# The context comes transposed, its features by two array halves, and its pieces are dealt by chunk: none in the first, 14 beside the output product

**Trace summary.** One profiled execution on the slowest core, in us unless ns is written; L12 is line 12 of the kernel. 1 busy time (PEld: TensorE's weight loads), 2 busy tenths in 40 slices (PEclk: granted clock), 3 DMA queues, 4 the chain that ended last, 5 costly groups with the idle time before them and its releaser, 6 DMA issues. The chain is left out here.

```text
span 1042.6 us, 17988 instructions; the slowest of 8 cores (1020.3 to 1042.6 us)
## 1 busy us (share of the span) xinstructions
PE 853.4 (82%) x6228; PEld 710.0 (68%) x6228; DVE 659.2 (63%) x2219; ACT 324.2 (31%) x858; POOL 547.8 (53%) x936
## 2 busy tenths in 40 slices
PE   4888878868987988679789886589998995778897
PEld 3777757757886886569678774477767874355683
DVE  1776777766777677668869988647656567114221
ACT  2343342332433344225233432133223321021110
POOL 3247576756566665657657768627565654000000
PEclk9997988786999899789889997689999996689899
DMA  7865445562685766266747631832221025058000
GB/s 184 234 196 152 77 155 103 100 156 76 205 150 153 145 157 155 58 180 140 201 109 173 177 90 31 219 136 63 84 83 56 29 70 184 1 169 306 1 1 20
DMA packets 47433, 129.68 MB, mean 124 GB/s; under 512 B 13104, under 2 KB 15216, under 8 KB 45680
## 3 DMA queue, kind: packets, MB, share of 16 engines
q1 hardware_dynamic: 44500, 125.45, 45.3%
q10 hardware_dynamic: 2844, 3.09, 1.0%
HBM read 126.45 MB, written 2.29 MB: 123 GB/s over the span
## 5 line engine op out<-in xcount | busy, mean ns | idle before, releaser
L1352 POOL TENSOR_TENSOR gs<-gs,D 128x336 f32<-128x336 f32 (+3 forms) x128 | 130.0, 1036 | 58.5 <-DMA gs<-packed_rows 57.1
L1595 DVE TENSOR_TENSOR tmp<-gs,ec 128x240 f32<-128x240 f32 (+7 forms) x480 | 121.9, 254 | 44.9 <-POOL gs L1352 29.8
L1598 DVE TENSOR_TENSOR ec<-ec,tmp 128x240 f32<-128x240 f32 (+7 forms) x480 | 128.7, 268 | 16.6
L1273 POOL TENSOR_TENSOR D<-D,A 128x32 f32<-128x32 f32 (+6 forms) x224 | 100.6, 449 | 15.8
L769 PE MATMUL qkvb<-xnT,wt 128*128 128x131 f32 x576 | 84.8, 303 | 10.8 <-DVE z L1476 8.9
L769 PE MATMUL ag<-xnT,wt 128*128 128x128 f32 x672 | 91.4, 286 | 0.0
L769 PE MATMUL yacc<-xnT,wt 128*128 128x131 f32 x576 | 81.5, 295 | 10.3 <-DVE z L1476 10.1
L769 PEld LDWEIGHTS qkvb<-xnT,wt 128*128 128x128 f32 x576 | 79.7, 215 | 14.3 <-issue 11.8
L769 PEld LDWEIGHTS ag<-xnT,wt 128*128 128x128 f32 x672 | 85.1, 200 | 2.2 <-issue 0.5
L769 PEld LDWEIGHTS yacc<-xnT,wt 128*128 128x128 f32 x576 | 76.5, 208 | 13.5 <-issue 12.3
L1395 POOL TENSOR_TENSOR mL<-mL,mask 128x256 f32<-128x256 f32 (+2 forms) x48 | 31.0, 653 | 103.2 <-ACT mL L1209 103.0
(11 more groups left out here) (235 smaller groups left out, 1742.6 us busy)
## 6 DMA issues: line engine op xcount, KB each, us to landing
wt<-in_wall SPq DMA_DIRECT2D x56, 512.0 KB, 5.5
wt<-in_wall SPq DMA_DIRECT2D x32, 768.0 KB, 6.3
gs<-packed_rows SPq DMA_DIRECT2D x32, 576.0 KB, 5.3
gs<-packed_rows SPq DMA_DIRECT2D x28, 280.0 KB, 5.8
wt<-in_wall SPq DMA_DIRECT2D x24, 256.0 KB, 5.6
Wgu<-in_wgu SPq DMA_DIRECT2D x2, 2816.0 KB, 26.0
bbc<-beta_rows SPq DMA_DIRECT2D x4, 1024.0 KB, 6.1
W<-in_w SPq DMA_DIRECT2D x3, 1024.0 KB, 11.6
```

The lines of the kernel that those rows point to most:

```text
L1273: mul = lambda out, x0, x1: chain.link(nc.gpsimd.tensor_tensor(out, x0, x1, ALU.mult))
L1352: nc.gpsimd.tensor_tensor(g, g, view(D, N % 2 * ROWS + ROW_AT[t0], [1, n], [0, qw]), ALU.mult).then_inc(dg_ready, 1)
L1595: chain.link(tt(tm, view(gs, N % NSLOT * 2 * ROWS + QW * ROW_AT[t], [QW * ROW(t), NH], [1, wd]), view(ec, e0, [QW * CH, NH], [0, wd]), ALU ...
L1598: ins = tt(rest, rest, tm, ALU.subtract)
```

**Old kernel.**

| what | value |
|---|---|
| time, median of 3 runs | 1038.56 us (1036.26 to 1038.94) |
| the profiled execution, its own time | 1044.31 us |
| its span on the slowest core (core 6) | 1042.6 us |
| spans of the eight cores | 1020.3 to 1042.6 us |
| mean granted TensorE clock, by core | 0.889 to 0.901 |
| TensorE busy | 853.4 us, 82% of the span |
| VectorE / GpSimd / ScalarE busy | 659.2 / 547.8 / 324.2 us |
| 660 to 680 us: TensorE busy, DMA share | 10.25 of 20 us, 1.01 |
| 740 to 780 us: TensorE busy | 39.04 of 40 us |

**Task.**

```python
k = heads(ctx, Wk, bk)                       # (1024, 512) @ (512, 512), 16 heads of 32
v = heads(ctx, Wv, bv)
k_prime = relu(einsum('bhnd,fd->bhnf', k, Wkf))      # 64 features per head
k_prime = k_prime * attention_mask[:, None, :, None]
kv    = einsum('bhnf,bhne->bhfe', k_prime, v)        # summed over the 1024 rows
k_sum = sum(k_prime, axis=2)
```

**Patch.** The host hands each tile of the context over with its features on the partitions, so the tile's transposes and ScalarE's copy of them go, and four tiles have a buffer instead of two; tile 0 is loaded first, tiles 1 to 3 behind the two weight matrices. The features of a tile are made as before by products with a block-diagonal weight, but the block covers two heads instead of four: the matmuls take 64 partitions and 128 columns each, alternate between the upper and the lower half of the array, and write two banks. The second feature piece is empty. The pieces are 64 in all, and their number per chunk is given by a table: groups (0,5,5,5), (3,4,4,3), (5,5,5,5), (5,5,5,5).

```diff
+CONTEXT_STEPS = ((0, 5, 5, 5), (3, 4, 4, 3), (5, 5, 5, 5), (5, 5, 5, 5))
...
-        return int(kind == "step" and slot[2] < 5)
+        return int(kind == "step" and slot[2] < CONTEXT_STEPS[g][slot[1]])
...
-CONTEXT = [("cT", 0, 0)]
+CONTEXT = []
 for _st in range(NST):
-    CONTEXT += [("cT", _st + 1, 0)] if _st + 1 < NST else []
...
+def context_banks(name):
+
+    kind, st, i = name
+    if kind == "kf":
+        return [] if i else [("kf", st, 0), ("kf", st, 1)]
+    return [] if kind == "kv" else [name]
...
-                    for st in range(2):
-                        sp.dma_start(sh.cx[:, st, :], ctx_in[st * P:(st + 1) * P, :]).then_inc(cx_in[st], 16)
+                    sp.dma_start(sh.ctxT[:, 0], ctx_in[0]).then_inc(cx_in[0], 16)
                     sp.dma_start(sh.WK, w6[W_KEY]).then_inc(ctx_loaded, 16)
                     sp.dma_start(sh.WV, w6[W_VALUE]).then_inc(ctx_loaded, 16)
+                    for st in range(1, NCX):
+                        sp.dma_start(sh.ctxT[:, st], ctx_in[st]).then_inc(cx_in[st], 16)
...
+                    if kind == "kf":
+                        if i:
+                            return
+
+                        emptied(("k", st, 1))
+                        outs = [bank(("kf", st, r)) for r in range(2)]
+                        for c in range(KT):
+                            for r in range(2):
+                                rows = slice(r * 2 * XD, (r + 1) * 2 * XD)
+                                last = mm(outs[r][:, c * P:(c + 1) * P], sh.kX[rows, b, c, :], sh.featk[rows, :], start=True, stop=True)
+                                if c == KT - 1:
+                                    last.then_inc(work_full, 1)
+                        return
...
-                    if kind == "cT":
-                        pe.wait_ge(cx_in[b], 16 * (st // 2 + 1))
-                        for k in range(KT):
-                            last = nc.tensor.transpose(out[:, k * P:(k + 1) * P], sh.cx[:, b, k * P:(k + 1) * P], ident[:])
...
-                    else:
-                        if i == 0:
-                            emptied(("k", st, 1))
-                        for c in range(2):
-                            last = mm(out[:, c * 4 * XF:(c + 1) * 4 * XF], sh.kX[:, b, 2 * i + c, :], sh.featk, start=True, stop=True)
...
-                    if kind == "cT":
-                        last = nc.scalar.activation(sh.ctxT[:, b], src.rearrange("p (k t) -> p k t", k=KT), ACT.Copy)
...
-            "ctx": a["ctx_2048"][b],
+            "ctx": a["ctx_2048"][b].reshape(NST, P, KT, P).transpose(0, 3, 2, 1),
```

More of the change, by code:

```diff
@@ L249, in ring_items @@
             if not more:
-                items += [(CONTEXT[t], "A") for t in ticks_of(g, slot, more) if t < len(CONTEXT) and CONTEXT[t][0] != "kv"]
+                items += [(name, "A") for t in ticks_of(g, slot, more) if t < len(CONTEXT) for name in context_banks(CONTEXT[t])]
     for part in range(NORM_PARTS):
@@ L295, in link @@
         self.eng.wait_ge(self.sem, self.mark(ins))
+NCX = 4
 class Shared:
@@ L316, in __init__ @@
         self.kp = view(self.kbq, 0, [XH * XF, 2], [1, XH * XF])
-        self.cx = view(self.kbq, 2 * XH * XF, [HID, 2], [1, HID])
-        self.ctxT = view(self.kbq, 2 * XH * XF + 2 * HID, [KT * P, 2], [P, KT], [1, P])
+        self.ctxT = view(self.kbq, 2 * XH * XF, [KT * P, NCX], [P, KT], [1, P])
         self.kX = view(self.A, 0, [KT * P, 2], [P, KT], [1, P])
@@ L321, in __init__ @@
         self.vext = view(self.wt[0], 0, [XH * VW, 2], [VW, XH], [1, VW])
-        self.featk = view(self.wt[0], 2 * XH * VW, [1, 4 * XF])
+        self.featk = view(self.wt[0], 2 * XH * VW, [1, 2 * XF])
         self.bv = view(self.wt[0], 2 * XH * VW + 4 * XF, [1, HID])
@@ L438, in delta_rule_phase @@
         wq_loaded = sem("wq_loaded")
-        cx_in = [sem(f"cx_in{s}") for s in range(2)]
+        cx_in = [sem(f"cx_in{s}") for s in range(NCX)]
         kv_ready = sem("kv_ready")
@@ L682, in context_loads @@
                     sp.wait_ge(work_full, ring.at[("UT", G0 - 1, NCK - 1)] + 1)
-                    for st in range(2):
-                        sp.dma_start(sh.cx[:, st, :], ctx_in[st * P:(st + 1) * P, :]).then_inc(cx_in[st], 16)
+                    sp.dma_start(sh.ctxT[:, 0], ctx_in[0]).then_inc(cx_in[0], 16)
                     sp.dma_start(sh.WK, w6[W_KEY]).then_inc(ctx_loaded, 16)
                     sp.dma_start(sh.WV, w6[W_VALUE]).then_inc(ctx_loaded, 16)
+                    for st in range(1, NCX):
+                        sp.dma_start(sh.ctxT[:, st], ctx_in[st]).then_inc(cx_in[st], 16)
                     sp.dma_start(sh.bv, rows3[0:HID].partition_broadcast(P)).then_inc(ctx_loaded, 16)
-                    sp.wait_ge(ctx_zero, 2)
+                    sp.wait_ge(ctx_zero, 1)
                     for h in range(4):
-                        sp.dma_start(sh.featk[h * XD:(h + 1) * XD, h * XF:(h + 1) * XF], wfeat[1]).then_inc(ctx_loaded, 16)
+                        sp.dma_start(sh.featk[h * XD:(h + 1) * XD, h % 2 * XF:(h % 2 + 1) * XF], wfeat[1]).then_inc(ctx_loaded, 16)
                     sp.dma_start(sh.WQ, w6[W_QUERY]).then_inc(wq_loaded, 16)
@@ L791, in context @@
                         return
-                    out = bank(name)
-                    if kind == "cT":
-                        pe.wait_ge(cx_in[b], 16 * (st // 2 + 1))
-                        for k in range(KT):
-                            last = nc.tensor.transpose(out[:, k * P:(k + 1) * P], sh.cx[:, b, k * P:(k + 1) * P], ident[:])
-                    elif kind == "k":
+                    if kind == "kf":
[10 more added lines that the diff above has]
+                        return
+                    out = bank(name)
+                    x = sh.ctxT[:, st % NCX]
+                    if kind == "k":
                         if i == 0:
-                            emptied(("cT", st, 0))
+                            pe.wait_ge(cx_in[st % NCX], 16 * (st // NCX + 1))
                             if st == 0:
@@ L804, in context @@
                             for k in range(KT):
-                                last = mm(out[:, c * P:(c + 1) * P], sh.WK[:, k, cols], sh.ctxT[:, b, k, :], start=(k == 0), stop=(k == KT - 1))
-                    elif kind == "v":
+                                last = mm(out[:, c * P:(c + 1) * P], sh.WK[:, k, cols], x[:, k, :], start=(k == 0), stop=(k == KT - 1))
+                    else:
                         for k in range(KT):
-                            last = mm(out[:, 0:HID // 2], sh.ctxT[:, b, k, :], sh.WV[:, k, i * HID // 2:(i + 1) * HID // 2],
+                            last = mm(out[:, 0:HID // 2], x[:, k, :], sh.WV[:, k, i * HID // 2:(i + 1) * HID // 2],
                                       start=(k == 0), stop=(k == KT - 1))
-                    else:
-                        if i == 0:
-                            emptied(("k", st, 1))
-                        for c in range(2):
-                            last = mm(out[:, c * 4 * XF:(c + 1) * 4 * XF], sh.kX[:, b, 2 * i + c, :], sh.featk, start=True, stop=True)
                     last.then_inc(work_full, 1)
@@ L1098, in context @@
                     b = st % 2
-                    if kind == "kv":
+                    if not context_banks(name):
                         return
                     src = arrived(name)
-                    if kind == "cT":
-                        last = nc.scalar.activation(sh.ctxT[:, b], src.rearrange("p (k t) -> p k t", k=KT), ACT.Copy)
-                    elif kind == "k":
+                    if kind == "k":
                         for c in range(2):
@@ L1116, in context @@
                             act.wait_ge(kv_used, st - 1)
-                        last = nc.scalar.activation(sh.kp[:, b, i * COLS:(i + 1) * COLS], src, ACT.Relu)
+                        for r in range(2):
+                            src = arrived(("kf", st, r))
+                            last = nc.scalar.activation(view(sh.kbq, b * XH * XF + r * P, [2 * P, KT], [1, P]),
+                                                        src.rearrange("p (c f) -> p c f", f=P), ACT.Relu)
+                            if r == 0:
+                                last.then_inc(work_by["A"], 1)
                     last.then_inc(work_by["A"], 1)
-                    if kind == "cT" and st + 2 < NST:
-                        act.dma_start(sh.cx[:, b, :], ctx_in[(st + 2) * P:(st + 3) * P, :]).then_inc(cx_in[b], 16)
+                    if kind == "v" and i and st + NCX < NST:
+                        act.dma_start(sh.ctxT[:, st % NCX], ctx_in[st + NCX]).then_inc(cx_in[st % NCX], 16)
                 def keep_sums():
@@ L1359, in context @@
                         pool.wait_ge(ctx_loaded, 16 * 7)
+                        pool.wait_ge(ctx_zero, 2)
                     if st >= 2:
```

**Estimate beforehand.** The prediction took TensorE's queue to set the pace in the last window. It summed 4 us net from the opening and 8 us from vanished matmul work to 12 us, giving 1026.5 us, with 1018 to 1034 holding it 8 times in 10.

**After the run.** Change in run time: +1.1%.

| | before | after |
|---|---|---|
| median | 1037.41 us (4 runs, 1035.08 to 1038.94) | 1050.62 us (4 runs, from 1048.71) |
| ratio after / before | | 1.0111, 95% interval 1.0069 to 1.0152 |
| the profiled execution, its own time | 1044.31 us | 1048.71 us |
| its spans by core | 1020.3 to 1042.6 us | 1032.4 to 1047.0 us |
| mean granted clock by core | 0.889 to 0.901 | 0.876 to 0.882 |

One execution after took 1121.79 us, with one die's cores at a clock of 0.75; it is left out of the ratio. The kernel became slower by 1.1%; the forecast was 1026.5 us.

What follows compares the result with a forecast made beforehand.

Steps and rivals of the forecast that it cites:

- Pieces wait at the nodes: TensorE's queue sets the pace.: Last window: VectorE waits at the nodes for products queued behind context pieces, 27.1 us at L1640 alone.
- With no piece in the first chunk the first node comes 11 us earlier, 4 us of it net.: Last window's opening: first node near 674 us instead of 685.0; pieces only move and chunk 1 waits for loads.
- The halves overlap and save 7.5 us, the transposes 5 us.: Context pieces: 128 alternating half-array feature products take 9.2 us instead of 16.7; 32 transposes, 5.0 us in all, vanish.
- Of these 12.5 us about 8 reach the end.: Last window: about 8 us of the vanished matmul work shortens the kernel, since VectorE's chain holds some chunks.
- The other side: no overlap, waits for two free banks, a lower clock after the idle opening, 1043 us.: Rival for the last window: halves at 0.139 us or more, these waits and this clock outweigh gains; slower given 0.04.
- The last group gets three pieces more: Last window's last group: three added pieces, one reason why only about 8 of 12.5 us should reach the end.

**Why the prediction was wrong.**

The main cause of the measured outcome is TensorE's granted clock in the last window (the last 128 tokens, four groups of four chunks): 0.91 before and 0.85 after on core 6, with two added falls to half (1.2 GHz). They make chunk 3 of the first group 17.9 us instead of 12.6 and chunk 3 of the third group 19.8 instead of 13.2, together 11.9 us; the window grew by 13.2 us, as the gains and losses of its other chunks nearly cancel. The first fall needs two things of the change at once, the feature products by array halves and the new dealing that puts them there; the second comes on every core only with both, and on some cores without one of them. With the products put back to the whole array, and the dealing and the transposed context kept, the window took 224.5 us against 240.3 us of the changed kernel on the same chip (eight cores each), 15.8 us less with about 7.5 us more of matmuls by the trace's prices; 10.9 us of it lie in the two chunks. On another chip it took 227.9 us. With the halves kept and five pieces in every chunk, the first of the two chunks ran at the full clock on all eight cores (14.0 us), the second took 13.2 us on four and 16.4 us on four, and the window took 236.5 us. What lies between these kernels in full kernel time could not be measured: those chips scattered by more than 10 us, and the medians with and without the halves, 1063.9 and 1060.9 us, do not differ.

- "Pieces wait at the nodes: TensorE's queue sets the pace." It did, but the conclusion that less work for it is less time holds only at one clock.
- "With no piece in the first chunk the first node comes 11 us earlier, 4 us of it net." The first half is right: the first chunk fell from 26.5 to 14.5 us, 12.0 us. The net was not measured alone. With the whole array the first group took 58.5 us against 65.6 before, 7 us less, but the last group, to which its pieces went, took 5 us more. In the changed kernel the first group's fourth chunk gave 5.3 us back.
- "The halves overlap and save 7.5 us, the transposes 5 us." Right as prices: the 16 instructions of a tile took 1.16 us, or 9.3 us for eight tiles, where 9.2 were forecast.
- "Of these 12.5 us about 8 reach the end." This is the step that failed. None did: behind the first three chunks, which became 6.5 us shorter, the window became 19.7 us longer. TensorE was busy 6.4 us longer in the window (core 6), not 12.5 us shorter, so about 19 us more than forecast went into it, most of it by the clock, which stood at half for 74 us of the window instead of 41, and its idle time grew by 5.6 us. The prediction took the clock of the rows for given, and did not ask where the shortened and the empty piece would come to stand: behind the state read (32 products of 64 columns), where it waits 2.09 us for a bank, and between two short products of the normalisation, where TensorE then waits 1.24 us.
- "The other side: no overlap, waits for two free banks, a lower clock after the idle opening, 1043 us." Waits for banks and a lower clock were named, the first as a direct cost and the second at the wrong place. The opening had a lower clock before as well (on core 6 0.73 and 0.88 in the first two chunks before, 0.67 and 0.78 after). The size, and the link between the two, were missed, and so was the weight: 0.04 for slower.
- "The last group gets three pieces more" was counted as small. It cost: its four chunks took 42.7 us before, 50.1 after, and 47.7 with the whole array, so about 5 us come from the dealing alone. In its third chunk TensorE waits 4.1 us for GpSimd's bias sum before the last sums:

```profile
877.05 1.98 PE L800 MATMUL qkvb<-wt,kbq 128*128 128x66 f32 x8 [4.08 <-POOL wt L1386]
```

That the clock is the means, and not only goes along, rests on a kernel that adds to the changed one four redundant products in the first place and eight in the second, 3.2 us in all: its window took 235.0 us against 240.3. The fourth chunk went back to 13.25 us on all eight cores with the clock kept, though the halved piece began only 0.1 us sooner behind the start of the state read (5.68 against 5.78 us, core 0). This is the firm part. The third group's last chunk went back to 13.1 us on three of eight cores only. For that chunk the wait of 1.24 us is not the whole reason. Where it stood, the clock fell on all 24 cores of three executions (the changed kernel twice, and once with redundant products in another place). Where it was gone, with the features by the whole array, the clock still fell on 7 of 16 cores, in the same state read, with no wait above 0.41 us in the 10 us ahead; in the kernel before it fell on none of eight. What decides it there is open. Left open too is what in the halves matters more, that half of the array's rows work or that TensorE stands idle; the redundant products filled both at once, and no run separates them.

The Trainium skill, "TensorE: Matmul & The Clock Gate", section "A second HAM failure mode: psum-queue depth-cycling", tells of a kernel that cycled through PSUM banks and whose small idle times between groups of matmuls made the clock swing between its two levels. The 2.09 us wait of this trace, which is for a bank and has the fall behind it, agrees with that; the 1.24 us wait is for ScalarE's copy and not for a bank. The Trainium skill, "TensorEngine Tiling (Array Packing)", section "Gotcha 1: PSUM Pressure", says that row tiles write different banks and so press on PSUM. The trace agrees: the halved piece takes two of the ring's three banks at once, and it waits 2.09 us for VectorE, where two one-bank pieces in the same place wait 0.96 us.

**What to carry to other kernels.**

When a change shortens or empties pieces in TensorE's queue, list where the short pieces land and what stands beside them, and read the granted clock there, before the saving is counted. A saving of 12.5 us of matmuls was worth less than nothing here, and 3.2 us of redundant ones shortened the window by 5.3 us. Try the parts of a change apart and together: the new order of the pieces took 9.4 us off the window with the whole array and added 4 to 5 us with the halves. And cut a long stage at marks that both kernels have: most single chunks agreed to 0.1 us on chips whose full times scattered by more than 10 us.

**What the runs showed of the hardware.**

One and the same stretch of instructions can keep or lose the clock. The last chunk of the third group, in the changed kernel with 3.2 us of redundant products added, took 13.1 us on three cores and 18.0 on four; on two of these cores, one of each kind, the starts ahead of the state read lie equally far apart to 0.01 us. In the changed kernel itself it took 19.6 to 20.8 us on all sixteen cores of two executions.

On the two other chips the granted clock of most cores stood at 0.81 for long in the first windows, with falls to half between. Two slices of core 3 of the kernel with whole-array features on the first of these chips (columns as in the windows above):

```profile
305.00:310.00 5.00, 5.00 (x34) 3.47 (x34) 4.61 (x20) 0.44 (x2) 4.31 (x14) 0.81 0.58 153
...
345.00:350.00 5.00, 5.00 (x53) 4.87 (x53) 2.20 (x9) 1.07 (x4) 1.18 (x2) 0.50 0.98 99
```

The Trainium skill, "TensorE: Matmul & The Clock Gate", section "Seeing it yourself", states a current limit that takes the whole die to 13/16 (0.8125) when three or more of its cores run dense matmuls. The first row agrees with that figure. The extent differs: in the execution with the 3.2 us of redundant products, cores 0, 1, 6 and 7 stood at 0.81 for 289 to 309 us each and cores 2 to 5 not at all (mean clocks 0.831, 0.838, 0.834 and 0.842 against 0.878 to 0.892), so here it came to pairs of cores. On the first chip, where the kernel before took 1037.4 us, the clock stood at 0.81 at no time on any core, before or after. In the last window it stood at 1.00 on all three chips where it had not fallen to half, but for the first microsecond on one core. That is why single chunks compare across chips here and full times do not.
